# Clearing the constant parts of the key planes and of the value tile at the head of the kernel, partly on VectorE, and waiting earlier for two signals of the first residual sum

### What does this kernel compute?

```python
# for each of the two sequences
a = layernorm(x); q, k, v = a @ Wq + bq, a @ Wk + bk, a @ Wv + bv
s = causal(q @ k.T / sqrt(128)); keep the 8 largest of each row
x = x + softmax(s_kept) @ v @ Wo + bo            # x1
z = layernorm(x)                                  # y = z + ffn(z), then x + y
h = rms(z, n1_w); q, k, v = heads(h @ wq.T), heads(h @ wk.T), heads(h @ wv.T)
q, k = rms(q, qn_w), rms(k, kn_w)                 # 16 heads of 8
y = z + zero_first_32(softmax(causal(q @ k.T / sqrt(8))) @ v @ wo.T)
xf = rms(y, n2_w); weights = two best of softmax(xf @ gate.T), renormed
out = x + y + zero_first_32(sum over 4 experts of weight * expert(xf))
```

### What was edited?

The four `pads` and `values.0` become the first five items of the list. `pads.0` to `pads.2` go to VectorE, behind its two opening memsets; `values.0` and `pads.3` stay on GpSimd, behind its opening constants. Their readers on ScalarE (`hi`, `takeV`) wait for the new signals. Two waits are also stated earlier: the fourth tile's `xn` signal ahead of the fifth tile's normalisation, and the bias signal ahead of the second and sixth reciprocal (`rden.1`, `rden.5`). The statements of `x1` stay; a wait that its engine has already passed gets no instruction again. The order of everything else is unchanged.

```diff
@@ SIDE
+        "pads": "vvvp",
+        "values": "p"}
@@ SCHEDULE
-takefold.0 ln.0 ln.1 takeX.0 idle.0@3 agg.0 pads.0 pads.1 root.0 root.1 takeq.0 fold.0@2 idle.1@1 idle.2@4 xT.0@2 ln.2 ln.3 fold.1@3 values.0 pads.2
+pads.0 pads.1 pads.2 values.0 pads.3 takefold.0 ln.0 ln.1 takeX.0 idle.0@3 agg.0 root.0 root.1 takeq.0 fold.0@2 idle.1@1 idle.2@4 xT.0@2 ln.2 ln.3
...
-choose.2 bias.0 takez.0 top.3 negm.3 negm.4 scores.6@2 choose.3 vo.1@6 pads.3 av.2@4 av.3@7 turn.4@5 rden.0 negm.5 select.2 rden.1 x1.0 bias.1 x1.1
+select.1 choose.2 bias.0 takez.0 top.3 negm.3 negm.4 scores.6@2 choose.3 vo.1@6 av.2@4 av.3@7 turn.4@5 rden.0 negm.5 select.2 rden.1 x1.0 bias.1 x1.1
@@ wait_sides
-        def wait_sides(eng, kind, n):
+        def wait_sides(eng, kind, n, each=1):
...
-                    eng.wait_ge(side_done[kind, e], SIDE[kind][:n + 1].count(e))
+                    eng.wait_ge(side_done[kind, e], each * SIDE[kind][:n + 1].count(e))
@@ normalise
+            if n == 4:
+                wait_sides(eng, "xn", 3)
@@ new, called for GpSimd and VectorE
+        def clear_pads(eng, n):
+
+            for i in range(3):
+                eng.memset(plane(n, i)[:, :, MROW + 2:SLOT].bitcast(F32), 0.0).then_inc(side_signal("pads", n), 1)
+            eng.memset(plane(n, 2)[:, :, MROW:MROW + 2].bitcast(F32), 0.0).then_inc(side_signal("pads", n), 1)
+            eng.memset(keys4(n, 6, 2), 1.0).then_inc(side_signal("pads", n), 1)
+
+        def clear_values(eng):
+
+            eng.memset(vg[:, :, :, 2 * HD:32], 1.0).then_inc(side_signal("values", 0), 1)
@@ scalar, hi and takeV
-                    act.wait_ge(pads_clear, 5 * (n + 1))
+                    wait_sides(act, "pads", n, 5)
...
-                    act.wait_ge(values_clear, 1)
+                    wait_sides(act, "values", 0)
@@ vector, rden
+                    if n % 4 == 1:
+                        dve.wait_ge(bias_added, n // 4 + 1)
```

More of the change, by code:

```diff
@@ L139 @@
         "moreh": "avav",
-        "select": "vvvvvvvv"}
+        "select": "vvvvvvvv",
+        "pads": "vvvp",
+        "values": "p"}
 RMS = 5
@@ L165 @@
 SCHEDULE = """
-takefold.0 ln.0 ln.1 takeX.0 idle.0@3 agg.0 pads.0 pads.1 root.0 root.1 takeq.0 fold.0@2 idle.1@1 idle.2@4 xT.0@2 ln.2 ln.3 fold.1@3 values.0 pads.2
-q.0@2 agg.1 takefold.1 takeX.1 takeq.1 exp.0 xT.1@5 exp.1 xn.0 xn.1 xn.2 xn.3 scores.0@2 scores.1@6 root.2 q.1@1 takevo.0 vo.0@3 takeX.2 ln.4 ln.5
-ln.6 scores.2@0 ln.7 takeT.0 exp.2 agg.2 takeT.1 top.0 takeq.2 xT.2@4 negm.0 negm.1 negm.2 exp.3 choose.0 scores.3@2 exp.4 turn.0@7 turn.1@6 takeT.2
-top.1 q.2@5 choose.1 takeT.3 av.0@0 av.1@6 exp.5 takevo.1 xn.4 xn.5 xn.6 xn.7 takeT.4 select.0 scores.4@4 turn.2@7 scores.5@0 turn.3@6 top.2 select.1
@@ L170 @@
-choose.2 bias.0 takez.0 top.3 negm.3 negm.4 scores.6@2 choose.3 vo.1@6 pads.3 av.2@4 av.3@7 turn.4@5 rden.0 negm.5 select.2 rden.1 x1.0 bias.1 x1.1
+pads.0 pads.1 pads.2 values.0 pads.3 takefold.0 ln.0 ln.1 takeX.0 idle.0@3 agg.0 root.0 root.1 takeq.0 fold.0@2 idle.1@1 idle.2@4 xT.0@2 ln.2 ln.3
+fold.1@3 q.0@2 agg.1 takefold.1 takeX.1 takeq.1 exp.0 xT.1@5 exp.1 xn.0 xn.1 xn.2 xn.3 scores.0@2 scores.1@6 root.2 q.1@1 takevo.0 vo.0@3 takeX.2 ln.4
+ln.5 ln.6 scores.2@0 ln.7 takeT.0 exp.2 agg.2 takeT.1 top.0 takeq.2 xT.2@4 negm.0 negm.1 negm.2 exp.3 choose.0 scores.3@2 exp.4 turn.0@7 turn.1@6
@@ L171 @@
+takeT.2 top.1 q.2@5 choose.1 takeT.3 av.0@0 av.1@6 exp.5 takevo.1 xn.4 xn.5 xn.6 xn.7 takeT.4 select.0 scores.4@4 turn.2@7 scores.5@0 turn.3@6 top.2
+select.1 choose.2 bias.0 takez.0 top.3 negm.3 negm.4 scores.6@2 choose.3 vo.1@6 av.2@4 av.3@7 turn.4@5 rden.0 negm.5 select.2 rden.1 x1.0 bias.1 x1.1
 scores.7@0 zT.0@6 takeT.5 stats.0 select.3 top.4 turn.5@4 stats.1 choose.4 kq.0@7 av.4@5 av.5@6 top.5 z.0 select.4 choose.5 top.6 rden.2 zT.1@0
 turn.6@1 select.5 zc.0 kq.1@0 choose.6 rden.3 x1.2 x1.3 turn.7@3 exp.6 exp.7 stats.2 stats.3 zroot.0 takekq.0 takez.1 top.7 z.1 av.6@1 takeT.6
-choose.7 v.0@2 v.1@3 idle.3@2 zT.2@2 zc.1 av.7@0 kq.2@5 qT.0@6 keyT.0@1 keyT.1@5 seed.0 select.6 select.7 v.2@3 keyT.2@2 keyT.3@4 takekq.1 rms.0
@@ L174 @@
[L174 to L193, removed]
@@ L194 @@
-root.5 out.6 out.7 hb.29@0 down.4@3 down.5@2 down.6@1 down.7@7 act.26 act.27 act.28 act.29
+choose.7 v.0@2 v.1@3 idle.3@2 zT.2@2 zc.1 av.7@0 kq.2@5 qT.0@6 keyT.0@1 keyT.1@5 seed.0 select.6 select.7 v.2@3 keyT.2@2 keyT.3@4 takekq.1 rms.0 m.0@5
+qT.1@2 zT.3@7 rden.4 rden.5 rms.1 x1.4 x1.5 takeT.7 stats.4 stats.5 rms.2 m.1@2 m.2@0 z.2 seed.1 takeV.0 hi.0 kq.3@5 moreh.0 mid.0 takez.2 v.3@7 m.3@3
+m.4@6 rms.3 rms.4 qT2.0@5 negm.6 qT2.1@1 keyT.4@2 keyT.5@0 s2.0@4 negm.7 rms.5 rms.6 hi.1 kn.0 rms.7 m.5@2 qT.2@0 takeV.1 zroot.1 s2.1@6 s2.2@0 nqk.0
@@ new lines @@
+m.6@4 m.7@2 mid.1 s2.3@6 zroot.2 rms.8 rms.9 v2.0@1 takekq.2 v2.1 v2.2 v2.3 m.8@5 qT.3@4 r1.0 lo.0 more.0 rden.6 r1.1 rden.7 moreh.1 takeK.0 x1.6 x1.7
+stats.6 stats.7 keyT.6@0 keyT.7@7 rms.10 m.9@2 more.1 takeQ.0 rms.11 qT2.2@1 qT2.3@4 m.10@6 s2.4@0 m.11@4 s2.5@2 z.3 rms.12 m.12@6 rms.13 rms.14
+s2.6@0 s2.7@2 seed.2 zc.2 zc.3 takeK.1 takeK.2 takeV.2 takeK.3 m.13@4 m.14@0 kn.1 mr.0 qT2.4@2 m.15@6 v2.4@2 v2.5 r1.2 m.16@3 takeQ.1 mr.1 mr.2
+qT2.5@1 v2.6 v2.7 rms.15 more.2 s2.8@5 rms.16 m.17@0 back.0@4 mr.3 s2.9@2 m.18@5 m.19@0 s2.10@2 v2.8@7 s2.11@5 hi.2 lo.1 v2.9 takez.3 m.20@2 qT2.6@1
@@ new lines @@
+rms.17 rms.18 mid.2 rms.19 mr.4 mr.5 moreh.2 r1.3 moreh.3 s2.12@5 back.1@4 takekq.3 m.21@0 s2.13@2 s2.14@5 v2.10 v2.11 v2.12 takeV.3 seed.3 mr.6
+more.3 takeQ2.0 takeQ2.1 s2.15@0 s2.16@5 sums.0 s2.17@3 takeK.4 takeK.5 v2.13 e2.0 takeQ.2 v2.14 v2.15 mr.7 mr.8 mr.9 mr.10 mr.11 mr.12 mr.13 mr.14
+mr.15 mr.16 sums.1 mr.17 inverse.0 heads.0 mr.18 mr.19 hi.3 e2.1 e2.2 s2.18@5 s2.19@1 mid.3 e2.3 takeQ.3 y.0 y.1 zroot.3 mr.20 mr.21 inverse.1 heads.1
+takeK.6 takeK.7 v2.16@0 v2.17 qT2.7@7 y.2 takeQ2.2 takeQ2.3 e2.4 e2.5 e2.6 e2.7 aoT.0@3 takeQ2.4 takeQ2.5 s2.20@4 s2.21@6 s2.22@1 sums.2 e2.8 e2.9
@@ new lines @@
+e2.10 e2.11 v2.18 v2.19 v2.20 takeQ2.6 s2.23@5 e2.12 e2.13 e2.14 proj.0@7 x2.0 x2.1 x2.2 base.0 e2.15 e2.16 e2.17 e2.18 s2.24@1 s2.25@3 sums.3 v2.21
+e2.19 v2.22 v2.23 logits.0 logits.1 logits.2 s2.26@5 s2.27@1 takeQ2.7 v2.24 v2.25 takeA.0 e2.20 e2.21 e2.22 e2.23 e2.24 inverse.2 logits.3 logits.4
+s2.28@3 inverse.3 xfT.0@7 s2.29@5 v2.26 v2.27 v2.28 v2.29 e2.25 e2.26 e2.27 gate.0@7 e2.28 heads.2 heads.3 weights.0 win.0 back.2@5 hb.0@1 hb.1@4
+back.3@0 win.1 win.2 hb.2@6 hb.3@7 hb.4@3 aoT.1@1 e2.29 weights.1 hb.5@0 hb.6@2 proj.1@1 takeF.0 hb.7@6 hb.8@5 act.0 act.1 act.2 gtanh.0 hb.9@7
@@ new lines @@
+hb.10@3 hb.11@6 silu.0 silu.1 act.3 kn.2 hb.12@4 x2.3 hb.13@1 hb.14@5 takeA.1 act.4 act.5 act.6 act.7 down.0@3 act.8 weights.2 x2.4 weights.3 base.1
+win.3 xfT.1@6 win.4 weights.4 weights.5 x2.5 glu.0 glu.1 weights.6 weights.7 weights.8 act.9 act.10 act.11 act.12 out.0 out.1 lo.2 down.1@0 down.2@1
+logits.5 logits.6 logits.7 act.13 takeF.1 act.14 act.15 act.16 hb.15@4 hb.16@2 gate.1@3 hb.17@6 hb.18@4 hb.19@7 logits.8 logits.9 win.5 win.6 silu.2
+out.2 weights.9 weights.10 win.7 win.8 win.9 out.3 hb.20@6 hb.21@5 weights.11 down.3@2 weights.12 weights.13 silu.3 weights.14 weights.15 weights.16
@@ L195 @@
+hb.22@6 hb.23@4 most.0 most.1 act.17 kn.3 weights.17 glu.2 glu.3 lower.0 hb.24@0 hb.25@1 act.18 act.19 hb.26@4 lo.3 act.20 most.2 most.3 hb.27@7
+gtanh.1 act.21 act.22 act.23 hb.28@6 act.24 act.25 out.4 out.5 most.4 most.5 most.6 most.7 root.3 root.4 root.5 out.6 out.7 hb.29@0 down.4@3 down.5@2
+down.6@1 down.7@7 act.26 act.27 act.28 act.29
 """
@@ L358, in build @@
         const_ready = sem("const_ready")
-        pads_clear = sem("pads_clear")
-        values_clear = sem("values_clear")
         lower_ready = sem("lower_ready")
@@ L615, in _ @@
                     pool.tensor_tensor(sn[:, 3, one], sn[:, 2, one], half[:, 0:1], ALU.pow).then_inc(root_ready, 1)
[L616 to L624, removed]
                 elif what == "lower":
@@ L675, in _ @@
                     pool.tensor_tensor(psel[:, n % 2, 0:wdt], prob[:, n % 2, 0:wdt], repl[:, n % 2, 0:wdt], ALU.subtract).then_inc(side_signal("select", n), 1)
+                elif what == "pads":
+                    clear_pads(pool, n)
+                elif what == "values":
+                    clear_values(pool)
                 elif what == "zc":
@@ L826, in _ @@
                     ins.then_inc(agg_done, 1)
+                elif what == "pads" and SIDE[what][n] == "v":
+                    clear_pads(dve, n)
+                elif what == "values" and SIDE[what][n] == "v":
+                    clear_values(dve)
                 elif what == "xn" and SIDE[what][n] == "v":
```

### What does the profiler show before the change?

The page is one execution under the profiler, slowest core; times in us unless marked ns, Lnnn a source line. Parts: engine busy times, 40 slices in busy tenths (PEclk is TensorE's granted clock), DMA queues, the critical chain, the costliest instruction groups (busy, mean ns, idle before and its releaser), DMA issues.

```text
span 98.0 us, 3267 instructions; the slowest of 8 cores (96.9 to 98.0 us)
## 1 busy us (share of the span) xinstructions
PE 92.4 (94%) x1266; PEld 71.7 (73%) x1266; DVE 79.2 (81%) x250; ACT 65.1 (66%) x157; POOL 32.1 (33%) x98
## 2 busy tenths in 40 slices
PE   6998999989999989999999999999999999999990
PEld 6885746659589969896885765554557779999990
DVE  0269998999999997979999999999983044796981
ACT  1415486065488998898689369247888999766640
POOL 7375655367050096472733701101014020020000
PEclk9999999999999999999999999999999999999999
DMA  2979893000000000000000000000000000000010
GB/s 45 264 221 347 242 306 105 13 3 0 0 13 0 13 10 0 7 7 7 0 3 7 0 7 0 0 7 0 0 7 0 7 0 10 0 0 0 7 30 27
DMA packets 2384, 4.19 MB, mean 43 GB/s; under 512 B 320, under 2 KB 1856, under 8 KB 2368
## 3 DMA queue, kind: packets, MB, share of 16 engines
q1 hardware_dynamic: 1936, 3.64, 12.8%
q10 hardware_dynamic: 432, 0.34, 1.3%
HBM read 3.72 MB, written 0.13 MB: 39 GB/s over the span
## 4 chain that ended last, share of the span: by engine, by line
PE 43%; DVE 33%; POOL 7%; issue 5%; ACT 4%; DMA 4%; DVEq 1%; POOLq 0%
PE ps L1295 9%; PE ps L1262 8%; DVE mx L909 7%; PE ps L1231 6%; PE ps L1247 5%; DVE m L831 5%; DVE repl L837 5%; DVE psel L845 5%; DMA xs<-in_x 4%; PE ps L1305 4%; PE ps L1071 2%; PE ps L1208 2%; PE ps L1233 2%; DVE tmp L496 2%; DVE tmp L490 2%
## 5 line engine op out<-in xcount | busy, mean ns | idle before, releaser
L909 DVE TENSOR_REDUCE mx<-ps 128x1 f32<-128x768 f32 (+3 forms) x22 | 23.7, 1116 | 0.4 <-PE ps L1233 0.3
L787 ACT ACTIVATE pt<-ps 128x512 f32<-128x512 f32 (+3 forms) x30 | 19.1, 686 | 3.2 <-PE ps L1252 1.5
L1231 PE MATMUL ps<-kst,qst 64*64 64x512 bf16 (+1 forms) x96 | 13.5, 349 | 0.0
L1262 PE MATMUL ps<-pt,vg 128*32 128x128 f32 (+3 forms) x240 | 10.3, 299 | 0.0
L729 ACT ACTIVATE prob<-ps,negm 128x128 f32<-128x128 f32 (+7 forms) x8 | 5.8, 742 | 5.1 <-DVE repl L837 4.1
L1162 PE MATMUL ps<-xT,qT 128*128 128x512 f32 (+3 forms) x24 | 9.1, 493 | 0.0
L1177 PE MATMUL ps<-vo,pselT 128*128 128x129 f32 x72 | 9.0, 277 | 0.0
L1177 PEld LDWEIGHTS ps<-vo,pselT 128*128 128x128 f32 x72 | 8.5, 191 | 0.8 <-ACT prob L729 0.6
L1247 PEld LDWEIGHTS ps<-qst,kst 64*128 64x128 bf16 x240 | 5.4, 94 | 4.6 <-issue 1.4
L1247 PE MATMUL ps<-qst,kst 64*128 64x64 bf16 (+3 forms) x240 | 8.4, 196 | 0.2
L1233 PE MATMUL ps<-cst,identb 64*64 64x256 bf16 x64 | 8.4, 269 | 0.0
(11 more groups left out here) (168 smaller groups left out, 213.7 us busy)
## 6 DMA issues: line engine op xcount, KB each, us to landing
w<-in_wts SPq DMA_DIRECT2D x1, 1024.0 KB, 10.2
w<-in_wts SPq DMA_DIRECT2D x1, 962.0 KB, 7.2
xq<-in_xp SPq DMA_DIRECT2D x1, 640.0 KB, 3.6
xs<-in_x SPq DMA_DIRECT2D x2, 128.0 KB, 3.5
xs<-in_x SPq DMA_DIRECT2D x1, 256.0 KB, 5.3
cst<-in_place SPq DMA_DIRECT2D x1, 160.0 KB, 7.5
w<-in_wqkvo ACTq DMA_DIRECT2D x1, 132.0 KB, 3.7
w<-in_wqkvo ACTq DMA_DIRECT2D x1, 128.0 KB, 3.7
```

The costliest lines, as they stand in the source:

```text
L787: nc.scalar.activation(pt[:, n % NPT, :, :, 0:wdt], two("s2", n, 2 * CH).rearrange("p (a n q) -> p a n q", a=2, n=4)[:, :, :, 0:wdt], ACT. ...
L909: v.tensor_reduce(mx[:, g, p:p + np_], two("m", n, np_ * keys).rearrange("p (n k) -> p n k", n=np_), AX_X, ALU.max, negate=True).then_inc( ...
L1231: last = mm(both[rr, at:at + wdt], stack(g)[rr, p + i, :], kst[rr, p + i, k0:k0 + wdt], start=True, stop=not diag)
L1262: last = mm(bank[32 * i:32 * i + 32, :, at:at + half], vg[:, kb, 4 * quad + i, :], pt[:, n % NPT, :, i, 0:half], start=first, stop=final)
```

### What were the times without the change?

| what | value |
|---|---|
| time, median of 3 runs | 99.69 us (99.54 to 99.86) |
| time of the profiled execution | 99.84 us |
| its span, slowest core | 98.0 us (cores 96.9 to 98.0) |
| TensorE matmul busy | 92.4 us, 94% |
| VectorE busy | 79.2 us, 81% |
| ScalarE busy | 65.1 us, 66% |
| GpSimd busy | 32.1 us, 33% |
| chain that ended last | PE 43%, DVE 33%, POOL 7%, issue 5%, ACT 4%, DMA 4% |
| granted TensorE clock | full in every slice |

### What was expected?

The prediction took VectorE, in list order, to carry the last-ending chain until about 43 us, then TensorE. With 0.4 to 0.5 us from the memsets and at most 0.1 from the waits: 99.69 - 0.5 = 99.2 us, range 98.7 to 99.7.

### Faster or slower?

New time over old: 0.9953, so close to no change.

The changed kernel takes 99.29 us (median of 6 runs, 99.19 to 99.41) against 99.64 us for the kernel before in the same comparison: a ratio of 0.9953, 95% interval 0.993 to 0.9975. That is 0.35 us won, by the interval 0.25 to 0.7 us. The profiled execution took 99.27 us; its span was 97.4 us.

The account below looks back on a forecast made before the run.

Parts of the forecast that it names:

- The held-up normalisation: First-stage pair at 7.26 us, lasting 1.54 us during GpSimd's memsets, should need some 0.6 us once these are moved.
- How much is passed on: Statistics start about 0.9 us earlier, but ScalarE's query copy until 8.85 us limits the gain at the first search to 0.4-0.5 us.
- That the time won would reach the end: Time won on VectorE near 8 us, 0.4 to 0.5 us, should reach the end if TensorE and ScalarE follow.
- The head: VectorE idles 3.37 us before its first statistics at 4.31 us; fifteen memsets of 0.15 us fit, so the cost is small.
- The earlier waits, "at most 0.1 us": Taking two sequencer steps of about 0.05 us each from the first x1 to where VectorE waits or works: at most 0.1 us.

### Why the prediction came out right in its time, and where it missed

The prediction said 99.2 us, range 98.7 to 99.7; 99.29 us was measured against 99.64 us. The main cause of the gain is that GpSimd's memsets no longer run at 7.2 us while VectorE normalises: 0.40 us. A delay of VectorE that slid off one place gave another 0.27 us, and the same kind of delay, which slid onto another place, took 0.22 us.

- **The held-up normalisation: right.** The prediction read one normalisation of 1478 ns among eight with a median of 344, beside GpSimd's memsets, as the two engines in each other's way. (There were two: the fourth, overlapped with the third, took 1280 ns.) After the change all eight take 336 to 348 ns. With two of the memset items put back at that place, and the rest of the change kept, one takes 1481 ns again and the time is 99.54 us. The Trainium skill, page "Trainium Architecture — The Big Picture", section "What this means for kernel authors", says that these two engines have a shared port pair under an exclusive lock. The trace agrees: the third normalisation took 1.13 us more than the median and ended 0.08 us after the last of GpSimd's six memsets.
- **How much is passed on: right.** It said 0.9 us at the statistics, 0.4 to 0.5 us at the first search for the eight largest, because ScalarE's copy of the queries sets that. Measured from the arrival of the input, the changed kernel is 0.94 us ahead after the normalisations and 0.42 us ahead at the search.
- **That the time won would reach the end: right up to the tail.** The changed kernel is 0.67 us ahead at the sixth search and still 0.66 us ahead at the first matmul of the down projections, 68 us later.
- **The head: right.** VectorE's memsets ended some 1.8 us before its input came. With three groups of planes and the values all cleared by GpSimd at the head instead, its first power came late and the first search was 0.32 us later.
- **The earlier waits, "at most 0.1 us": wrong.** This is the step that failed. At the first x1 the changed kernel gained 0.41 us, and 0.27 us of it lasted; and the waits had no part in it. The statement made ahead of the prediction, that a wait already passed gets no instruction again, was wrong too: the trace has two more wait instructions of VectorE after the change (74 against 72), as x1 keeps its own. What stood ahead of the first x1, the first addition of the attention's result to a row, was a stall of some 0.4 us of VectorE's sequencer at a fixed place of its instruction stream. With only the memsets moved, and the waits as before, the distance from the reciprocal to the first x1 fell from 0.50 to 0.09 us. With 15 useless memsets added to the kernel before and nothing else, it fell to 0.09 us as well and the time to 99.35 us.
- **The tail: not foreseen.** The prediction had no term for a cost behind 20 us. The changed kernel has a gap of 0.28 us ahead of one expert sum at 91.7 us, which the kernel before has not, and loses 0.22 us by it. With six useless memsets put into an idle stretch at 75 us the gap went and the last expert sum came 0.23 us earlier (99.16 us, which the times alone do not tell from 99.29). With the two earlier waits left out, and with them two instructions, the gap was absent too, the last expert sum came 0.19 us earlier and the time was 99.07 us, the lowest of all. So the earlier waits, counted as a gain of up to 0.1 us, cost 0.2 us.

The sum by the traces: 0.40 us from the memsets, 0.27 us from the stall that slid off the first x1, less 0.22 us from the stall that slid onto the expert sum, is 0.45 us; 0.44 us was read at the last expert sum, and 0.35 us in the times. That the total came close to the forecast is in part luck: the two steps that were left out, +0.27 and -0.22 us, nearly cancel.

Stays open: why the sequencer stalls there. The traces point to the loading of instructions: a transfer that the profile counts as instructions follows the tail's place by 0.50 to 1.07 us on every core of all eight kernels, also where the place was moved (the numbers stand in the last section). But it starts after the stall, so the stall is not the wait for that transfer, and no run changed how instructions are loaded.

### What carries over to other kernels?

An instruction of some 0.34 us that takes 1.5 us once, while the neighbour engine runs a row of memsets, is worth moving the memsets to an idle stretch; count what the next engine in the chain lets through, not what the instruction loses. Where a small change of one engine's instruction count moves the time by a few tenths of a microsecond, compare the two traces engine by engine since the arrival of the input, and look for a gap with no releaser that has moved. Before a gain or loss is put down to an edit, add the same number of useless instructions to the old kernel and see whether they do it too.

### What did the runs show of the hardware?

- VectorE's sequencer has a delay of some 0.4 us at two places of its recorded stream, counted from zero. The 59th instruction is, in the kernel before, the second wait of the first x1: it starts 0.48 to 0.49 us after the first wait on all eight cores, where the same two waits are 0.07 us apart in the seven other kernels. The 315th is, in the changed kernel, the fourth expert sum: it starts 0.44 us after the wait ahead of it on all eight cores, where 0.07 us is the rule when it stands at another place. The two places are 256 instructions apart. The Trainium skill, page "Runtime: NRT & Kernel Launch", section "Instruction fetch mechanics", says that instructions are loaded in blocks of 256 and that the cost of crossing from one to the next is mostly hidden. The spacing of the two places agrees, the transfers do not quite, as the next point says; the cost here was hidden or not by what stood at the place: 0.28 us of idle engine in the changed kernel, none that can be seen with the memsets moved alone.
- Transfers of 8192 bytes that the profile counts as instructions go with VectorE's place in its stream. One starts 0.50 to 1.07 us after the 315th recorded instruction on all eight cores of all eight kernels. With six useless instructions added at 75 us it comes 1.33 us earlier than in the changed kernel (medians since the first statistics, 86.98 against 88.31 us), while the four transfers of this size ahead of it from 29 us on keep their times within 0.05 us. Another comes in every kernel when 182 to 185 of VectorE's instructions have started, about midway between the two places (46.6 us in the kernel before, 38.8 us in the changed one). This suggests blocks of about 128 instructions, half of the page's. VectorE is in operations of up to 1.2 us there, and no delay was found. That these are VectorE's own transfers, and the size of its blocks, are inferred from this.
- With the memsets moved alone, the operations at the 315th place keep their usual distance of 0.19 us; it stands behind an expert sum of 0.32 us and an operation of 0.15 us. In the changed kernel, where it comes right behind a wait, the engine is idle. That a sequencer which is ahead of its engine hides the stall is the reading that fits, not shown by a run of its own.
- GpSimd's row of six memsets and a VectorE normalisation, at 7 us in four of the kernels: the normalisation ends 0.08 us after the end of a memset, and of 32 cores that was the sixth on 22, the third on eight and the first on two. So an instruction of 0.34 us takes 1.48, 1.20 or 0.94 us, by where in the row it gets in.
